# Writing out the engine loops of a fused attention and quantised FFN kernel

### Which function is being tuned?

```python
xn = layernorm(x)                                   # x: [2, 1024, 512], f32
# attention: 32 query heads, 8 key/value heads, head size 128, sliding window of 128 keys
q, k, v = rope(xn @ wq), rope(xn @ wk), xn @ wv
attn = softmax(where(j <= i and j > i - 128, q @ k.T / sqrt(128), -big))
s = (attn @ v) @ wo
# FFN with quantised activations (int4, int8) and ternary weights, inner width 1376
xq = int4_quant(xn)
inter = int8_quant((xq @ up.T) * relu(xq @ gate.T) ** 2)
out = x + s * silu(inter @ down.T)
```

### What does the change do?

Every `Fori` loop on an engine becomes a Python loop that runs while the program is built. The instructions that work on data are the same, in the same order on each engine. The iteration number is then a constant, so that addresses and the values in waits are constants too, and no engine computes them in registers or branches back. The program text is as long as what it executes.

```diff
     def loops(eng, body):
 
         body(0, False)
-        with eng.Fori(1, ITERS - 1) as it:
+        for it in range(1, ITERS - 1):
             body(it, False)
         body(ITERS - 1, True)
...
             body(0, False)
-            with sp.Fori(1, KV_HEADS) as it:
+            for it in range(1, KV_HEADS):
                 body(it, False)
...
             body(KV_HEADS, False, stores=(TPB - 2, TPB - 1))
-            with sp.Fori(KV_HEADS + 1, ITERS - 1) as it:
+            for it in range(KV_HEADS + 1, ITERS - 1):
                 body(it, False)
...
             body(0, False, fresh=True)
-            with dve.Fori(1, KV_HEADS) as it:
+            for it in range(1, KV_HEADS):
                 body(it, False)
             body(KV_HEADS, False, fresh=True)
-            with dve.Fori(KV_HEADS + 1, ITERS - 1) as it:
+            for it in range(KV_HEADS + 1, ITERS - 1):
                 body(it, False)
...
         step(0, 0)
         step(1, 1)
-        with eng.Fori(1, TILES // 2 - 2) as i:
+        for i in range(1, TILES // 2 - 2):
             for ring in range(2):
                 step(2 * i + ring, ring)
```

### What does the profiler show before the change?

How to read it: one execution, slowest core, us unless ns; L and a number is a source line. 1 busy time by engine, 2 the same in 40 slices (tenths; PEclk the granted TensorE clock), 3 DMA queues, 4 the chain that set the end, 5 groups by cost and what they waited for, 6 DMA issues and landing times. The chain is left out here.

```text
span 1620.4 us, 27755 instructions
## 1 busy us (share of the span) xinstructions
PE 1517.6 (94%) x7754; PEld 1208.0 (75%) x7770; DVE 1225.8 (76%) x2052; ACT 1015.2 (63%) x2590; POOL 893.4 (55%) x698
## 2 busy tenths in 40 slices
PE   5899999999999999999999999999999999869997
PEld 4778787877777778878787877777778778655553
DVE  6777777787777778777777787777778777776886
ACT  4666667666666666666666666666666666554443
POOL 4555555465555555555555465555555555244775
PEclk9999999999999999999999999999999999989998
DMA  6001010111010010102010111010010101520322
GB/s 208 20 21 49 27 49 26 36 33 41 26 49 26 24 44 19 55 19 100 26 49 26 36 34 41 26 49 26 27 41 19 55 19 36 209 95 27 108 96 95
DMA packets 82292, 81.51 MB, mean 50 GB/s; under 512 B 5008, under 2 KB 58256, under 8 KB 82128
## 3 DMA queue, kind: packets, MB, share of 16 engines
q1 hardware_dynamic: 82256, 81.09, 15.4%
HBM read 70.58 MB, written 10.49 MB: 50 GB/s over the span
## 5 line engine op out<-in xcount | busy, mean ns | idle before, releaser
L1027 POOL TENSOR_TENSOR prob<-prob,rinv 128x512 f32<-128x512 f32 x128 | 133.8, 1045 | 324.5 <-DVE rinv L792 324.5
L440 PE MATMUL bank<-xn_hi,w_hi 128*128 (+1 forms) x768 | 306.0, 398 | 3.9 <-DVE rot_a L760 2.4
L440 PE MATMUL bank<-xn_lo,w_hi 128*128 (+1 forms) x768 | 301.1, 392 | 0.0
L440 PE MATMUL bank<-xn_hi,w_lo 128*128 (+1 forms) x768 | 300.9, 392 | 0.0
L1018 POOL TENSOR_TENSOR q_lo<-rot_a,q_hi 128x512 fp32r<-128x512 f32 x128 | 173.9, 1359 | 190.8 <-ACT q_hi L589 190.8
L1005 POOL TENSOR_TENSOR rot_b<-rot_b,cos_sin 128x512 f32<-128x512 f32 x160 | 214.2, 1339 | 5.8 <-ACT rot_b L575 5.8
L542 PE MATMUL bank<-wo_hi,o_hi 128*128 128x512 f32 x512 | 211.5, 413 | 1.4 <-DVE o_lo L886 1.4
L767 DVE TENSOR_TENSOR rot_a<-rot_a,rot_b 128x512 f32<-128x512 f32 x160 | 197.7, 1236 | 17.0 <-POOL rot_b L1005 16.0
L589 ACT ACTIVATE q_hi<-rot_a 128x512 fp32r<-128x512 f32 x128 | 80.5, 629 | 206.4 <-DVE rot_a L767 206.4
L668 ACT ACTIVATE pt_hi<-pt 128x512 fp32r<-128x512 f32 x128 | 81.0, 633 | 194.3 <-DVE pt L907 190.9
L542 PE MATMUL bank<-wo_hi,o_lo 128*128 128x512 f32 x512 | 201.4, 393 | 0.0
(11 more groups left out here) (124 smaller groups left out, 3415.5 us busy)
## 6 DMA issues: line engine op xcount, KB each, us to landing
raw<-in_L_attn_wq_dram SPq DMA_DIRECT2D x64, 256.0 KB, 2.7
raw<-in_L_attn_wo_dram SPq DMA_DIRECT2D x64, 256.0 KB, 3.1
raw<-in_L_attn_wk_dram SPq DMA_DIRECT2D x16, 256.0 KB, 2.6
raw<-in_L_attn_wv_dram SPq DMA_DIRECT2D x16, 256.0 KB, 2.5
xt<-in_L_attn_x_dram SPq DMA_DIRECT2D x16, 256.0 KB, 4.1
attention_scratch<-acc SPq DMA_DIRECT2D x16, 256.0 KB, 2.9
x_in<-in_L_attn_x_dram SPq DMA_DIRECT2D x16, 256.0 KB, 2.7
att_in<-attention_scratch SPq DMA_DIRECT2D x16, 256.0 KB, 3.0
```

What stands on the lines that cost most here:

```text
L440: last = pe.matmul(bank[:, :], w[:, c, k, :], rhs, start=(k == 0 and i == 0), stop=(k == KT - 1 and i == 2))
L1027: pool.tensor_tensor(cur, cur, over_keys(rinv[:, j % 2, :]), ALU.mult).then_inc(s_prob, 1)
```

### How long did it take before?

| what | before |
|---|---|
| time, median of 3 runs (lowest to highest) | 1620.86 us (1619.33 to 1622.2) |
| span of the profiled execution | 1620.4 us, 27755 instructions |
| TensorE matmuls busy | 1517.6 us, 94% |
| VectorE busy | 1225.8 us, 76% |
| ScalarE busy | 1015.2 us, 63% |
| GpSimd busy | 893.4 us, 55% |
| mean granted TensorE clock | 0.989 of full speed |

### What was predicted before the run?

TensorE was taken to bound the looped stretch. Gains of 2 to 5.6 us in attention and at most 0.5 us in the second stage stood against instruction-fetch risk; the forecast was 1619.0 us, range 1612 to 1627, without an exact sum.

### Faster or slower?

About level: a run takes 0.33% less time than it did.

The kernel takes 1616.13 us (median of 6 runs, 1612.43 to 1620.76) against 1621.01 us before (6 runs, 1619.33 to 1622.2). The ratio is 0.9967 with a 95% interval of 0.9955 to 0.9979, so it is 0.33% faster, 4.9 us.

A forecast was written before the change was run, and what follows sets the result against it.

The forecast's parts named there:

- likeliest case: Whole kernel: within 0.2% of the time before, no change that counts, chance 0.52; faster had 0.26, slower 0.22.
- Register work and branches on the other engines end before TensorE needs them: Attention loop: other engines' loop overhead does not hold TensorE up; its idle time differs by under 0.2 us.
- TensorE's idle time in two stretches: Attention: 2.97 us idle in written-out iteration 0 against 3.15 looped, of 86.70 us each; 14 x 0.15 = 2 us.
- Iteration 8: Attention iteration that VectorE and SyncE have written out already; it leaves TensorE 86.80 - 83.92 = 2.88 us idle.
- 14 x 0.4 = 5.6 us from the waits for pt_lo: Attention: TensorE waits 1.5 us in iteration 0, 1.9 us looped; 5.6 us if loops are worth all that difference.
- 2 us from the idle time: Attention, smaller size of the gain: 14 iterations x 0.15 us of TensorE idle time give 2 us.
- TensorE's own are covered by matmuls already queued: Attention loop: TensorE's own register work and branches are hidden behind queued matmuls; no separate size given.
- Ten looped tiles can return 0.5 us at most: Second stage (FFN): TensorE is busy 8.45 of 8.50 us in a looped stretch, so at most 0.5 us returns.
- The slower case: Attention: instruction fetch falls behind, one exposed 2.7 us fetch per iteration, 14 x 2.7 = 38 us, about 1658 us; chance 0.22.

### Why was the prediction right in its range and wrong in its likeliest case?

The forecast was 1619.0 us, within 1612 to 1627, no change that counts as the likeliest case (0.52, against 0.26 for faster). Writing out the loops brought 1616.13 us against 1621.01 us, a ratio of 0.9967 (0.9955 to 0.9979). The range held the time, but the likeliest case was not what came: the forecast lay 1.9 us under the 1620.86 us that it started from, and the gain was 4.9 us. A range of 15 us is wide beside such a gain, so that it held the time says little for the working.

The main cause: in a loop, VectorE and ScalarE make some of their waits on a register instruction, and the instruction that works on data follows it 0.08 to 0.09 us later than where the wait is its own. Four such places per iteration lie on the path to TensorE, two on each of these engines. With them gone TensorE's wait for pt_lo, the low part of the attention weights that VectorE makes, fell from 0.43 to 0.15 us at one place of an iteration, and the step that ends with its transposes of prob, the attention weights, from 1.48 to 1.40 us; an iteration got about 0.37 us shorter. With VectorE's loops alone written out the attention stretch (from the first to the last of a copy that ScalarE makes once per iteration) fell from 1301.0 to 1299.2 us, with ScalarE's alone to 1298.5 us; 1.8 + 2.5 is the 4.3 us that everything together gave (1296.7 us).

- "Register work and branches on the other engines end before TensorE needs them": this step failed. TensorE is 96% busy in an iteration, but one of its waits for pt_lo ends a chain over VectorE and ScalarE that has no slack, and its transposes of prob end a chain from VectorE over ScalarE to GpSimd. What is added to these is added to the iteration: register instructions put back at one wait on VectorE, in 13 iterations of the written-out kernel, made the stretch 5.5 us longer.
- The evidence for that step was TensorE's idle time in two stretches cut at fixed times, 2.97 us in the written-out iteration 0 and 3.15 us in a looped one, and it was called small. Over 14 iterations 0.18 us are 2.5 us (the forecast multiplied 0.15), and the rest is not in the idle time: the matmuls' ends are modelled, and the wait for prob is listed nowhere, though the step that ends in it went from 1.48 to 1.40 us. The length of an iteration, from one event to the same event of the next, shows it in the trace of the kernel before: 86.49 us for the written-out iteration 0, 86.84 for the next.
- Iteration 8, which VectorE and SyncE have written out and which leaves 2.88 us idle, was read as a sign that nothing is to be gained. Between equal events it took 86.62 us, about 0.2 us less than the iterations beside it (86.84 and 86.79). That is two register instructions at 0.09 us, so VectorE's part of the gain was in the trace already.
- The sum had two sizes for the attention, 14 x 0.4 = 5.6 us from the waits for pt_lo and 2 us from the idle time; it came to 4.3 us. The waits were the better guide: written out, a looped iteration's 1.9 us became 1.6 us, close to the 1.5 us of iteration 0. The forecast leaned to the lower figure.
- "TensorE's own are covered by matmuls already queued" held: its loop written out alone left the stretch at 1301.2 us.
- "Ten looped tiles can return 0.5 us at most" held in its number: 111.96 us of the FFN became 111.48 us. But it was worked out as idle time of 0.05 us in each tile, and what went was some 0.08 us in every second tile, once per pass of the loop; that the two agree is luck. Which engine's loop it was stays open.
- The slower case, one exposed fetch of 2.7 us in each iteration, did not come: the instruction queue grew from 0.25 to 1.06 MB, at 0.3% of the DMA engines, and iterations got shorter. The Trainium skill (Runtime: NRT & Kernel Launch, Instruction fetch mechanics) says that the sequencer streams its program in blocks of 16 KiB by itself and that this is mostly hidden; the trace agrees for this queue, with 65 packets for 1.06 MB, while in the second one they are half as large (62 for 0.51 MB). The same section says that a taken branch to a place outside the two blocks at hand forces a fetch before execution goes on, and that this is one reason why kernels prefer full unrolling; no run here shows that a branch of the attention's loops cost anything.
- One delay of 0.25 us did come with the written-out program, and it took that much from the gain. In one iteration VectorE starts an instruction 0.44 us after the one before it, against 0.19 us in the others, though the trace has the semaphores that it waits for raised 0.27 us earlier, and TensorE waits that much longer for pt_lo:

```profile
610.04 0.49 DVE L862 TENSOR_SCALAR xt<-xt,xk 128x512 f32<-128x512 f32 x1 [0.28 <-DVE xk L860]
```

The kernel with VectorE's loops alone written out has it at the same instruction of the same iteration; the kernel before and those that write out another engine's loops and leave VectorE's as they were have no such step. Two kernels with other changes to VectorE's program have such delays at other places (one of 0.24 us, two of 0.35 us). Whether they are the fetch of the program no run shows.

The single times scatter by 8 us after the change (1612.43 to 1620.76) and the mean granted TensorE clock goes from 0.993 in the shortest to 0.986 in the longest; the trace shows it falling between the attention and the FFN, where TensorE idles between its transposes, and near the start and the end, but not in the attention's loop. That scatter is wider than the gain, so the gain is read from the stretches: 4.3 us of attention and 0.5 us of FFN make up nearly all of the 4.9 us between the medians.

### What carries over to other kernels?

A loop on an engine can cost time where the wait that ends last sits on a register instruction, in a chain without slack; look for these in the order of instructions, and write out that engine's loop before all others. Here two of five engines held all of the attention's gain. To judge it beforehand, compare the length of a written-out iteration with that of a looped one between equal events, and multiply even a tenth of a us by the iterations: here 0.35 us over 13 iterations is an estimate of 4.6 us, beside the 4.3 us measured.

### What was not expected of the hardware?

A register instruction ahead of a wait was free: three fewer of them on VectorE left the stretch from negmax to xn_lo, its row maxima and the end of the scaling chain, at 1.82 us. One with the wait on it cost 0.09 us at two places of that chain, and three from the wait on 0.37 us. The Trainium skill (Perfetto Trace Analysis, Sequencer Loop) says that a sequencer pushes engine instructions with their waits into a queue, but executes control instructions itself. The runs agree in so far as only those control instructions cost time that held a wait or came after it. Not each of these did: the one ahead of xn_lo holds a wait too, and xn_lo starts 0.41 us after the instruction before it both in the loop and written out; that instruction takes 0.49 us itself.

A delay of 0.08 us in k_hi (the high part of k) on ScalarE reached TensorE through two other engines: with ScalarE's loop written out GpSimd's next three instructions came 0.09 us earlier, and so did the end of VectorE's pt_lo beside them. That pt_lo took 1.78 us, against 0.69 us at most other places (1.64 and 1.73 us at two). The Trainium skill (SBUF — State Buffer, Practical consequences) says that a VectorE instruction with two inputs in SBUF contends with GpSimd's reads; pt_lo has two, and its longer time beside GpSimd fits, but no run here took GpSimd away, so that cause is not shown.
